# A slot table with 64-byte rows, semaphores for GpSimd's drains, an earlier load of the context values, and the maxima's transfers on ScalarE's queue

**Profiler page.** One profiled execution on the slowest core, in us unless ns is written; L12 is line 12 of the kernel. 1 busy time (PEld: TensorE's weight loads), 2 busy tenths in 40 slices (PEclk: granted clock), 3 DMA queues, 4 the chain that ended last, 5 costly groups with the idle time before them and its releaser, 6 DMA issues. The chain is left out here.

```text
span 1573.6 us, 24210 instructions
## 1 busy us (share of the span) xinstructions
PE 1159.2 (74%) x6053; PEld 791.5 (50%) x6054; DVE 803.5 (51%) x1891; ACT 439.9 (28%) x820; POOL 763.4 (49%) x995
## 2 busy tenths in 40 slices
PE   4886238999999963899577776867100899999994
PEld 4775125666666641555344444544100676666663
DVE  2664836888888853677455555454101222222221
ACT  1443012222222211555233433324000222222221
POOL 1565314666666641556445464546321455555553
PEclk8998668999999985999787888788555899999997
DMA  5565121111110003456575757552000344333332
GB/s 165 189 215 190 54 68 34 41 40 40 40 40 20 0 24 101 113 143 153 84 100 83 120 75 112 89 93 63 7 7 1 49 56 60 54 57 58 56 59 34
DMA packets 107204, 117.42 MB, mean 75 GB/s; under 512 B 28508, under 2 KB 90973, under 8 KB 107151
## 3 DMA queue, kind: packets, MB, share of 16 engines
q1 hardware_dynamic: 78690, 74.75, 23.0%
q0 software_dynamic: 22848, 32.99, 10.2%
q10 hardware_dynamic: 5613, 9.05, 2.3%
HBM read 78.13 MB, written 38.22 MB: 74 GB/s over the span
## 5 line engine op out<-in xcount | busy, mean ns | idle before, releaser
L1384 DVE TENSOR_REDUCE c_negmax<-c_ps_s 128x2 f32<-128x512 f32 x256 | 165.3, 684 | 142.5 <-PE c_ps_s L1584 142.2
L1347 ACT ACTIVATE c_probs<-c_ps_t 128x1024 f32<-128x1024 f32 x128 | 130.8, 1022 | 200.8 <-PE c_ps_t L1596 200.3
L1910 PE MATMUL e_ps_h<-w,e_xT 128*128 x568 | 184.1, 468 | 1.5 <-ACT e_xT L1816 1.5
L1794 POOL DMA_INDIRECT out_dram<-e_y,e_row x71 | 112.0, 1578 | 130.8 <-DMA out_dram<-e_y,e_row 109.1
L922 PE MATMUL f_ps_h<-guT,b_qT 128*128 128x352 f32 x512 | 164.3, 476 | 3.8 <-ACT b_qT L769 3.7
L1596 PE MATMUL c_ps_t<-c_qst,c_kst 99*128 99x256 bf16 x512 | 91.1, 308 | 80.7 <-DMA c_qst<-c_mT 79.9
L1609 PE MATMUL c_ps_o<-c_probs,c_va 128*32 128x256 f32 x1024 | 129.5, 391 | 28.1 <-POOL c_probs L1165 28.0
L1910 PEld LDWEIGHTS e_ps_h<-w,e_xT 128*128 128x128 f32 x568 | 103.3, 192 | 49.6 <-issue 4.0
L922 PEld LDWEIGHTS f_ps_h<-guT,b_qT 128*128 128x128 f32 x512 | 98.0, 196 | 58.6 <-issue 10.6
L1582 PE MATMUL c_ps_s<-c_kst,c_qst 96*128 96x256 bf16 x512 | 109.3, 307 | 6.3 <-DVE c_negmax L1384 3.4
L933 PE MATMUL f_ps_d<-dnT,f_hqT 128*128 128x256 f32 (+1 forms) x384 | 97.3, 396 | 17.7 <-DVE x L840 15.8
(11 more groups left out here) (284 smaller groups left out, 2168.8 us busy)
## 6 DMA issues: line engine op xcount, KB each, us to landing
k_parts<-a_kp POOLq DMA_DIRECT2D x16, 384.0 KB, 3.0
c_kst<-k_parts SPq DMA_DIRECT2D x32, 192.0 KB
q_parts<-c_qp SPq DMA_DIRECT2D x16, 384.0 KB, 13.8
c_qst<-q_parts SPq DMA_DIRECT2D x32, 192.0 KB
w<-in_L_ffn_w_dram ACTq DMA_DIRECT2D x8, 704.0 KB, 6.4
a_x<-in_x_dram SPq DMA_DIRECT2D x16, 256.0 KB, 3.6
a_ctx<-in_ctx_dram SPq DMA_DIRECT2D x16, 256.0 KB, 4.4
a_ck<-in_ctx_heads_dram SPq DMA_DIRECT2D x16, 256.0 KB, 3.3
```

The source lines that it names most:

```text
L1347: nc.scalar.activation(probs[:, g % 4], ps_t[:].rearrange("p h (t s) -> p h t s", t=TT), ACT.Exp).then_inc(exp_done, 1)
L1384: nc.vector.tensor_reduce(negmax[:, h], ps_s[:, j].rearrange("p (t s) -> p t s", t=TT), X, ALU.max, negate=True).then_inc(max_done, 1)
L1794: pool.indirect_dma_start(out, bass.IndirectOffsetOnAxis(ap=row[:, p:p + 1], axis=0), yt[:, p], None, compute_op=ALU.add).then_inc(added, 16)
L1910: m = nc.tensor.matmul(ps_h[:, p, q, 0:EF], xT[:, p, c], w1[:, bass.ds(off + (c * 2 * EF + q * EF), EF)], start=(c == 0), stop=(c == CH - 1))
```

**Starting point.**

- median of 3 runs: 1572.2 us (lowest 1568.86)
- profiled execution, its own time: 1575.28 us
- its span: 1573.6 us
- granted TensorE clock, mean: 0.866
- busy: PE / DVE / POOL / ACT: 74% / 51% / 49% / 28%
- windowed attention's steps, 625 to 1110 us: busy PE / DVE / POOL / ACT: 368.30 / 269.11 / 250.86 / 198.42 us
- clock and DMA share in that stretch: 0.85, 0.56
- 1250 to 1573.6 us (experts): PE busy, clock: 287.41 us, 0.98

**Reference program.**

```python
# windowed attention: q = layernorm(x), keys and values = ctx, 16 heads of 16, |i - j| <= 128
scores = einsum('bhcid,bhcjd->bhcij', q_c, k_c)
probs  = softmax(where(valid, scores, big_neg))
x = x + einsum('bhcij,bhcjd->bhcid', probs, v_c)
# experts, on x3 = layernorm(x)
probs = softmax(x3 @ router_weight)                 # (tokens, 8)
_, topk_idx = top_k(probs, 2)
y = einsum('th,ehf->tef', x3, w1); y1, y2 = split(y, 2)
o = einsum('tef,efh->teh', silu(y1) * y2, w2)
x = x + einsum('teh,te->th', o, probs * one_hot(topk_idx).sum(1))
```

**Change tried.**

1. A slot of the table, and with it `token`, `numbers` and `tokens` in SBUF, is 16 integers (64 bytes) long instead of one. The filling of the table becomes four transfers in pieces of 64 bytes, in the place of one of 66 long rows; the wait for them stays in the weights' block.
2. In `pool_scale`, `pool_count` and `pool_slots` each drain of GpSimd is replaced by a wait for a semaphore that the instruction before raises.
3. The load of the context values is issued within the step two ahead of their use, where it was issued at the start of the step before it.
4. The maxima's three small transfers for each half step are issued by ScalarE's queue (`act_max`) instead of GpSimd's (`pool_max`), after group 1 and after group 6.
5. The last step issues four of the indirect transfers that stood behind it.

```diff
@@ -43,6 +43,7 @@
 WIDE = D + EXPERTS
+LINE = 16
 
@@ -164,9 +165,9 @@
                 nc.gpsimd.tensor_copy(k.mask[:], k.maskf[:]).then_inc(ids, 1)
-                nc.gpsimd.iota(unused[:], [[0, 4], [1, P]], base=B * S, channel_multiplier=0).then_inc(blanks, 1)
+                nc.gpsimd.iota(unused[:], [[0, ROWS // 4], [0, LINE]], base=B * S, channel_multiplier=1).then_inc(blanks, 1)
                 nc.gpsimd.memset(blank[:], 0.0).then_inc(blanks, 1)
-                nc.gpsimd.iota(k.numbers[:], [[P, NT]], base=0, channel_multiplier=1).then_inc(ids, 1)
+                nc.gpsimd.iota(k.numbers[:], [[P, NT], [0, LINE]], base=0, channel_multiplier=1).then_inc(ids, 1)
                 nc.gpsimd.affine_select(out=k.earlier[:], in_=k.ones[:, 0:EXPERTS * EXPERTS].rearrange("p (e f) -> p e f", e=EXPERTS),
@@ -183,10 +184,12 @@
                 act.wait_ge(blanks, 2)
-                act.dma_start(table.rearrange("(q a) o -> q (a o)", q=ROWS // 4), unused[:].rearrange("q a p -> q (a p)")).then_inc(k.blanked, 16)
+                for q in range(4):
+                    rows = table[q * (ROWS // 4) * P:(q + 1) * (ROWS // 4) * P]
+                    act.dma_start(rows.rearrange("(a p) o -> p a o", p=P), unused[:]).then_inc(k.blanked, 16)
                 act.dma_start(x3n[B * S:B * S + P], blank[:]).then_inc(k.blanked, 16)
                 act.dma_start(out[B * S:B * S + P], blank[:, 0:D]).then_inc(k.blanked, 16)
-                act.wait_ge(k.blanked, 48)
+                act.wait_ge(k.blanked, 16 * 6)
 
@@ -1077,6 +1082,12 @@
 
+        def sp_load_values(sp, n):
+
+            sp.wait_ge(va_ready, n)
+            sp.sem_inc(seen, 1)
+            sp.dma_start(cv[:], tok(ctx_in, n)).then_inc(ld_cv, 16)
+
         def sp_store_x3(sp, n):
@@ -1094,25 +1105,22 @@
 
-        def pool_max(pool, n, p, half):
-
-            pool.wait_ge(tm_out, 2 * n + half + 1)
-            pool.sem_inc(taken, 1)
+        def act_max(act, n, p, half):
+
+            act.wait_ge(tm_out, 2 * n + half + 1)
+            act.sem_inc(act_taken, 1)
             for s in range(3):
-                pool.dma_start(qst[KS + s:KS + s + 1, p, half * HH:(half + 1) * HH], mT[s * HH:(s + 1) * HH, half]).then_inc(m_in[half], 16)
+                act.dma_start(qst[KS + s:KS + s + 1, p, half * HH:(half + 1) * HH], mT[s * HH:(s + 1) * HH, half]).then_inc(m_in[half], 16)
 
         def sp_step(sp, n, i, p):
             if has(n + 2):
                 sp_store_q(sp, n + 2)
-            if has(n + 1):
-                sp.wait_ge(va_ready, n + 1)
-                sp.sem_inc(seen, 1)
-                sp.dma_start(cv[:], tok(ctx_in, n + 1)).then_inc(ld_cv, 16)
             if has(n + 2):
                 sp.wait_ge(st_done, G * n + 4)
                 sp.sem_inc(seen, 1)
                 sp_stack_k(sp, n + 2, p, 0)
                 sp_stack_q(sp, n + 2, p, 0)
+                sp_load_values(sp, n + 2)
             if earlier(n, 1):
@@ -1137,6 +1145,7 @@
                         sp_stack_q(sp, n, n, half)
+                sp_load_values(sp, 1)
                 steps(sp, lambda *a: sp_step(sp, *a))
@@ -1176,27 +1185,27 @@
                 pool.sem_inc(taken, 1)
-                nc.gpsimd.tensor_scalar(spread3[:], moments[:, :, 1], EPS, None, ALU.add)
-                pool.drain()
-                nc.gpsimd.tensor_tensor(rstd3[:, p], spread3[:], k.neghalf[:, 0:TT], ALU.pow)
-                pool.drain()
-                nc.gpsimd.tensor_tensor(spread3[:], moments[:, :, 0], rstd3[:, p], ALU.mult)
-                pool.drain()
+                nc.gpsimd.tensor_scalar(spread3[:], moments[:, :, 1], EPS, None, ALU.add).then_inc(scale_step, 1)
+                pool.wait_ge(scale_step, n * 3 + 1)
+                nc.gpsimd.tensor_tensor(rstd3[:, p], spread3[:], k.neghalf[:, 0:TT], ALU.pow).then_inc(scale_step, 1)
+                pool.wait_ge(scale_step, n * 3 + 2)
+                nc.gpsimd.tensor_tensor(spread3[:], moments[:, :, 0], rstd3[:, p], ALU.mult).then_inc(scale_step, 1)
+                pool.wait_ge(scale_step, n * 3 + 3)
+                pool.sem_inc(taken, 1)
                 nc.gpsimd.tensor_scalar(shift3[:, p], spread3[:], -1.0, None, ALU.mult).then_inc(x3_scaled, 1)
 
-            def pool_count(pool, ready, read, t0, t1):
+            def pool_count(pool, j, ready, read, t0, t1):
 
                 pool.wait_ge(chosen_ready, ready)
                 after(pool, ranked, read)
                 pool.sem_inc(taken, 1)
                 if t0 == 0:
-                    nc.gpsimd.tensor_copy(k.count[:, 0], k.count[:, 2 * TT])
-                    pool.drain()
+                    nc.gpsimd.tensor_copy(k.count[:, 0], k.count[:, 2 * TT]).then_inc(count_step, 1)
                 for t in range(t0, t1):
-                    m = nc.gpsimd.tensor_tensor(k.count[:, t + 1], k.count[:, t], chosen[:, t], ALU.add)
-                    if t < t1 - 1:
-                        pool.drain()
-                m.then_inc(counted, 1)
+                    pool.wait_ge(count_step, j * (2 * TT + 1) + t + 1)
+                    nc.gpsimd.tensor_tensor(k.count[:, t + 1], k.count[:, t], chosen[:, t], ALU.add).then_inc(count_step, 1)
+                pool.wait_ge(count_step, j * (2 * TT + 1) + t1 + 1)
+                pool.sem_inc(counted, 1)
 
@@ -1204,8 +1213,9 @@
                 nc.gpsimd.tensor_copy(token[:, t0:t1], k.numbers[:, bass.ds(j * (2 * TT) + t0, t1 - t0)])
-                nc.gpsimd.tensor_tensor(places[:, 0, t0:t1], both_slots[:, t0:t1], places[:, 1, t0:t1], ALU.subtract)
-                pool.drain()
+                nc.gpsimd.tensor_tensor(places[:, 0, t0:t1], both_slots[:, t0:t1], places[:, 1, t0:t1], ALU.subtract).then_inc(slot_step, 1)
+                pool.wait_ge(slot_step, ready)
+                pool.sem_inc(taken, 1)
                 nc.gpsimd.tensor_copy(slot[:, :, t0:t1], places[:, :, t0:t1]).then_inc(slots_ready, 1)
@@ -1213,7 +1223,7 @@
                     pool.indirect_dma_start(table, bass.IndirectOffsetOnAxis(ap=slot[:, c, t:t + 1], axis=0),
-                                            token[:, t:t + 1], None).then_inc(scattered, 16)
+                                            token[:, t], None).then_inc(scattered, 16)
 
@@ -1232,36 +1242,31 @@
                 pool_values(pool, 0, 0)
-                pool_max(pool, 0, 0, 0)
 
                 def step(n, i, p):
                     for g in range(G):
                         pool_cut(pool, n, g)
-                        if g == 0:
-                            pool_max(pool, n, p, 1)
                         if g == 2 and has(n + 1):
                             pool_values(pool, n + 1, 1 - p)
-                        if g == 5 and has(n + 1):
-                            pool_max(pool, n + 1, 1 - p, 0)
                         if g == 6 and has(n + LEAD):
                             pool_low(pool, n + LEAD)
                         if g == 3 and earlier(n, 1):
                             pool_scale(pool, n - 1, 1 - p)
                         if g == 1 and p == 0 and earlier(n, 4):
-                            pool_count(pool, i - 1, i - 2, 0, 2 * TT)
+                            pool_count(pool, i - 2, i - 1, i - 2, 0, 2 * TT)
                         if p == 1 and earlier(n, 5):
                             if g == 1:
                                 pool_slots(pool, i - 2, i - 1, (i - 2) * (4 * TT * 16), 0, 2 * TT)
                             if g in (4, 7):
                                 pool_scatter(pool, g // 5, i - 1)
+                            if not has(n + 1) and g in (3, 6):
+                                pool_scatter(pool, TT + g // 5, i - 1)
                         if p == 0 and earlier(n, 6) and g in (4, 7):
                             pool_scatter(pool, TT + g // 5, i - 2)
-                pool.wait_ge(k.blanked, 48)
+                pool.wait_ge(k.blanked, 16 * 6)
                 steps(pool, step)
                 last = B // 2 - 1
-                pool_scatter(pool, TT, last - 1)
-                pool_scatter(pool, TT + 1, last - 1)
-                pool_count(pool, last, last - 1, 0, 2 * TT)
+                pool_count(pool, last - 1, last, last - 1, 0, 2 * TT)
                 pool_slots(pool, last - 1, last, (last - 1) * (4 * TT * 16), 0, 2 * TT)
@@ -1338,6 +1343,7 @@
                     act_middle(act, n)
+                act_max(act, 0, 0, 0)
 
@@ -1352,6 +1358,10 @@
                             act_middle(act, n + LEAD)
+                        if g == 1:
+                            act_max(act, n, p, 1)
+                        if g == 6 and has(n + 1):
+                            act_max(act, n + 1, 1 - p, 0)
                         if g == 2 and has(n + LEAD):
@@ -1774,7 +1784,7 @@
                         sp.sem_inc(k.seen, 1)
-                        sp.dma_start(k.tokens[:, bass.ds(n, 1)], table[bass.ds(first, P)]).then_inc(listed[p], 16)
```

(23 more changed lines are left out.)

**After the run.** Run time went down by 10.5%.

| | before | after |
|---|---|---|
| median, us | 1570.53 | 1403.57 |
| ratio, 95% interval | | 0.8946 [0.892, 0.8972] |
| span of the profiled execution, us | 1573.6 | 1402.6 |
| start to the first load behind the first barrier | 21.67 | 38.98 |
| first load to the first exponential of the windowed attention | 607.6 | 608.3 |

What follows compares the result with a forecast made beforehand. Bounds: GpSimd's four drains at the attention's end, TensorE's waits for maxima, and the first barrier's wait for the table's fill. Savings of 65, 35 and 5 us against 45 us for the fill: 1572 - 105 + 45 = 1512 us, between 1435 and 1585.

Steps and rivals of the forecast that it cites:

- the end of the attention: Behind the last step: removing 56.5 us of GpSimd's drains and some 10 us of the last landing saves about 65 us.
- the steps of the attention: In the 16 attention steps: 35 us saved on TensorE's waits for maxima, and perhaps 5 us by other parts.
- the maxima: TensorE's 79.9 us of waits in the attention: moving the maxima to another queue saves 35 us.
- the rest: Earlier context values and moved indirect transfers may add 5 us of saving.
- other waits: TensorE in the attention: after keeping 2 us for each of 16 waits, others take a quarter of what is left.
- the reason given for the maxima: In the attention: maxima travel on GpSimd's queue among indirect transfers, so another queue cuts the 79.9 us of waits.
- the fill of the table: Ahead of the first barrier: 33,792 pieces at 13 to 40 ns move it by 11 to 69 us, taken as 45.
- The strongest way to the other side: At the table's fill: 64-byte pieces take 90 ns each, barrier at about 195 us, total 1641 us; chance of slower 0.17.

**Why the forecast fell short of the gain.**

**The main cause of the outcome.** Before the change the slots of the table lay 4 bytes apart, and each indirect transfer wrote 128 tokens' numbers, many of them into neighbouring slots, as the tokens of one expert are numbered in a row. Such transfers landed late and held up transfers of ScalarE's and SyncE's queues too. On one chip the kernel before took 1545.7 us, the kernel with every part of the change but 4-byte rows 1527.3 us, and the same with 64-byte rows (and the drains kept) 1399.2 us. The 16 steps of the attention took 472.8 us with the 4-byte rows and 347.7 with the wide ones. Wide rows alone, with everything else as before, gave a ratio of 0.9385 [0.933, 0.944]. And with slots 64 bytes apart of which only 4 bytes are written the steps took 346.1 us: the distance between the slots decides, and not the size of a write. That the 64 bytes which up to 16 slots shared are the unit is a reading: distances other than 4 and 64 bytes weren't tried.

**Right: the end of the attention.** The forecast took some 65 us off the stretch behind the last step, since it read the late landing as many 4-byte writes that fall close together. It lost 66.3 us (117.1 to 50.8), and 63.6 with the wide rows alone, where the four drains stayed and stopped GpSimd for 5.2 us in all instead of 56.5. The forecast had put this to the removal of the drains and the wide rows together; the rows alone do nearly all of it. With 4-byte rows and no drains the end still took 88.2 us, as GpSimd then waited 11.69 and 15.09 us for the transfers themselves before it overwrote what they read. The drains added to that where the rows were narrow: with them, with the context values loaded late, and with four transfers not yet moved into the last step, the end took 108.6 us on the same chip. With wide rows it was 51.1 us with drains and 50.8 without.

**Wrong: the steps of the attention, the step that made the miss.** The forecast took 35 us for the maxima and 5 us for the rest; the steps lost 121.9 us. It had started from the 79.9 us in which TensorE waits for maxima, kept 2 us for each of the 16 waits, and let other waits take a quarter of what was left. Three things came otherwise. The waits for maxima fell by 61.6 us, to 18.3 (1.1 us each). Other waits took nothing over: TensorE's remaining idle time fell as well, by 15.5 us, most of it waits for GpSimd's cut of the window (26.7 to 7.0 us). And the forecast had no term for TensorE's clock: the same matmuls took 44.8 us less, 317.15 us at a granted clock of 0.97 instead of 361.91 at 0.86. The three make up the 121.9 us.

The clock goes with the stops. In the kernel before TensorE stood still for up to 10.94 us at a time, and the work right behind that stop ran at half speed:

```profile
749.62 0.61 PE L1596 MATMUL c_ps_t<-c_qst,c_kst 99*128 99x256 bf16 x4 [1.33 <-DMA c_qst<-c_mT]
...
777.01 0.56 PEld L1596 LDWEIGHTS c_ps_t<-c_qst,c_kst 99*128 99x128 bf16 x4 [11.42 <-DMA c_qst<-c_mT]
...
777.02 1.04 PE L1596 MATMUL c_ps_t<-c_qst,c_kst 99*128 99x256 bf16 x4 [10.94 <-DMA c_qst<-c_mT]
...
777.00:784.00 7.00, 6.98 (x34) 5.65 (x35) 2.89 (x6) 2.05 (x2) 2.68 (x6) 0.50 0.20 27
```

The four matmuls took 1.04 us behind the stop of 10.94 us and 0.61 behind one of 1.33, and from 777 to 784 us the granted clock was 0.50, the lower of its two levels (1.2 GHz). The weight load's wait of 11.42 us is the same stop under a second name. So the weight loads' 39.9 us of waits for maxima are not to be added to the matmuls' 79.9: all of TensorE's idle time in the steps was 108.8 us.

The other transfers got faster with the maxima. In the kernel before, between 760 and 1100 us, the queries' store and the context values' load landed after these medians:

```profile
q_parts<-c_qp SPq DMA_DIRECT2D x8, 384.0 KB, 18.3
...
c_cv<-in_ctx_dram SPq DMA_DIRECT2D x9, 256.0 KB, 18.8
```

and in the kernel after, between 770 and 1000 us, after these:

```profile
q_parts<-c_qp SPq DMA_DIRECT2D x8, 384.0 KB, 9.5
...
c_cv<-in_ctx_dram SPq DMA_DIRECT2D x9, 256.0 KB, 7.4
```

(Ahead of the first transfer into the slot table, between 640 and 750 us, they took 11.9 and 12.1 us in the kernel before.) The measure that the trace of before had to offer is the length of a step: 22.9 us ahead of the first transfer into the slot table, 33.7 us for the ten steps behind it, an excess of 108 us. It holds the waits of all kinds and the slower clock.

**Wrong: the reason given for the maxima.** The forecast took them to be late because they stood behind indirect transfers in GpSimd's queue. Moved to ScalarE's queue, with nothing else changed, they were still waited for, 70.7 us in place of 79.9, and the kernel took 0.9864 of before, the same within 2%. With wide rows and the other parts in place, putting them back on GpSimd's queue shortened the steps from 348.8 to 337.2 us. That part of the change cost some 12 us there. The Trainium skill, "DMA: Bandwidth & Descriptors", section "Issuing engines are not separate DMA queues", says that transfers issued by ScalarE, SyncE or GpSimd all run on the same 16 DMA engines and interleave, whichever engine started them. The traces agree: in one step of the attention the maxima on ScalarE's queue were used 18.7 us after their issue with 4-byte rows, and 3.9 us after it with wide rows.

**The rest of the steps' gain** (394.2 us with wide rows alone, 348.8 with all) depends on which queue issues the maxima. With drains and maxima on GpSimd, the earlier load of the context values took off 33.6 us; without the drains and with four transfers moved into the last step, the steps fell by 23.4 us more, to 337.2. Over these 57 us TensorE's waits for maxima fell from 24.8 to 8.6 us, those for the cut of the window, which GpSimd makes, from 26.4 to 8.8, and its busy time from 339.3 to 315.0. With the maxima on ScalarE's queue the same parts are worth less: the earlier load 5.5 us of the steps, or 9 to 14 us of the whole time by the medians, and the drains nothing (347.7 with, 348.8 without). That pattern is measured; that the path goes through the issue of the maxima is argued from it. How the 23.4 us divide between drains and moved transfers wasn't tried.

**Mis-sized: the fill of the table.** The forecast had the first barrier wait for the table's fill before the change, and come 11 to 69 us later with small pieces; it took 45 us, from 13 to 40 ns for a piece and DMA engine. The barrier came 17.3 us later. Before the change it did not wait for the fill: the DMA engines were idle from about 16 us on, and the barrier at 21.32 us followed VectorE's last preparation of the weights:

```profile
20.56 0.41 DVE L219 COPY obias<-ps_w 128x256 f32<-128x256 f32 x1
```

After the change the fill did set the barrier. It started at 5.35 us beside the loads of the weights, which let some 12,000 of its 33,792 pieces pass until 20 us; the other 22,000 passed alone until about 36 us, at 87 GB/s or 11.8 ns for a piece and engine, just below the lower bound. The 40 ns came from a store of only 16 pieces for each engine, whose slices were less than half busy, and so was no measure of a full queue. No row showed the 13 ns.

**The strongest way to the other side**, 90 ns for a piece of the fill and 1641 us, did not come about: no row showed such a piece, and in the fill it took 11.8 ns.

The Trainium skill, in "DMA: Bandwidth & Descriptors", section "Specifications", puts the least transfer for full rate at 512 bytes and says that below it the DMA engine does a read-modify-write. By that rule writes of 4 and of 64 bytes are of one kind. With 64 bytes from slot to slot the runs agree: the steps took 346.1 us with 4-byte writes and 348.8 with 64-byte ones. Only writes 4 bytes apart were slow. Whether those are such read-modify-writes that wait for one another within 64 bytes is not shown by any run here; it would fit.

**What to carry to other kernels.**

Where one indirect transfer writes small rows to DRAM that lie side by side, give each row 64 bytes of its own, even if only 4 are written; the price is a larger table and its fill. When a loop grows longer at the point where some transfers begin, take the whole excess of its length as what they may cost, and not the one row of waits that names a victim: here TensorE's slower clock behind its stops cost 44.8 us beside the waits. Never add a matmul's wait and the wait of its weight load; they are one stop. And read a long stop at a drain first as the time of the transfers that were issued before it: shorten that, and the drain may stay.

**What the hardware showed that was not expected.**

- Small writes of one queue hold up others: with 4-byte rows TensorE waited 113.7 us for maxima that ScalarE's queue brings in, with 64-byte rows 18.3 us. In one step those maxima, issued between two pairs of transfers into the slot table, were used 18.7 and 3.9 us after their issue.
- The distance between the written rows decides, at 4 bytes written for each: with all other parts of the change in place the 16 steps took 472.8 us at a distance of 4 bytes and 346.1 us at 64.
- A fill of DRAM in 64-byte pieces, alone on the 16 DMA engines, runs at 11.8 ns for a piece and engine (87 GB/s).
- Stops make the work behind them slower: four matmuls took 1.04 us behind a stop of TensorE of 10.94 us and 0.61 behind one of 1.33, and over the 16 steps the same matmuls took 361.91 us at a granted clock of 0.86 and 317.15 at 0.97.
- A drain of GpSimd behind four indirect transfers lasted 11.7 to 13.3 us with 4-byte rows and 1.1 to 1.4 us with 64-byte rows.
